# A third of sixteen scan states whose input product is made by GpSimd and whose decay lies in PSUM

## What was changed

State 4 joins states 8 and 12 in OWNS. It no longer has a spread by TensorE or an input product by VectorE; it has a load of b_row, a product by GpSimd into own_in and a decay in PSUM. OWN_LOADS are the states at which SyncE issues the three loads, OWN_INPUTS those behind whose product GpSimd makes the three inputs: behind states 1, 5 and 9, where before it was 4 and 8. In `ahead`, the order of ScalarE's decays, states 4 and 5 change places: 5 is made at state 1, and 4 at state 2. The split of B on GpSimd stays.

```diff
-OWNS = (8, 12)
+OWNS = (4, 8, 12)
 PLAIN = NS - len(OWNS)
...
-        OWN_LOADS, OWN_INPUTS = ((2, 8), (4, 8))
+        OWN_LOADS, OWN_INPUTS = ((0, 5, 9), (1, 5, 9))
...
-                ahead = {0: (1, 2), 1: (3, 4), 2: (5,)}
+                ahead = {0: (1, 2), 1: (3, 5), 2: (4,)}
                 ahead.update({s: (s + 2,) for s in range(4, NS - 2) if s != 9})
```

## What the kernel has to compute

```python
h = jnp.exp(dt_t[..., None] * A) * h + (dt_t * u_t)[..., None] * B_t[:, None, :]
y_t = jnp.einsum('bds,bs->bd', h, C_t)
```

## The kernel as it stood

| | us |
|---|---|
| median of 3 runs | 3963.67 (3961.84 to 3963.87) |
| the profiled execution | 3957.71 |
| its span | 3955.9 |
| DVE busy | 3664.2 (93%) |
| PE busy | 3467.3 (88%) |
| POOL busy | 3371.5 (85%) |
| ACT busy | 2411.1 (61%) |

### Its profile

The page is one execution under the profiler, slowest core; times in us unless marked ns, Lnnn a source line. Parts: engine busy times, 40 slices in busy tenths (PEclk is TensorE's granted clock), DMA queues, the critical chain, the costliest instruction groups (busy, mean ns, idle before and its releaser), DMA issues.

```text
span 3955.9 us, 38768 instructions
## 1 busy us (share of the span) xinstructions
PE 3467.3 (88%) x9107; PEld 1335.9 (34%) x9264; DVE 3664.2 (93%) x2518; ACT 2411.1 (61%) x2532; POOL 3371.5 (85%) x1738
## 2 busy tenths in 40 slices
PE   4889988898888898998988999889898888987888
PEld 2333333333333333333333333333333333332222
DVE  4999999999999999999999999999999999995556
ACT  3444444454676667766666766667766667754665
POOL 4999999999999999999999999999999999991000
PEclk9999999999999999999999999999999999998999
DMA  5556566556555655655656666656666656652322
GB/s 172 197 201 202 197 201 208 190 191 201 186 193 188 203 194 202 206 199 199 205 195 201 203 200 200 203 195 201 201 204 197 203 199 197 202 191 99 115 97 95
DMA packets 268649, 745.07 MB, mean 188 GB/s; under 512 B 58048, under 2 KB 76224, under 8 KB 268448
## 3 DMA queue, kind: packets, MB, share of 16 engines
q1 hardware_dynamic: 268576, 744.22, 56.9%
HBM read 687.79 MB, written 22.74 MB: 180 GB/s over the span
## 4 chain that ended last, share of the span: by engine, by line
PE 35%; POOL 27%; issue 17%; DVE 8%; ACT 7%; DMA 4%; SPq 2%; POOLq 1%; ACTq 0%; DVEq 0%
PE psum L1108 21%; POOL prod L643 15%; PE psum L1128 5%; PE psum L1096 3%; DVE hst L1413 3%; POOL dtu L680 3%; POOL y L685 3%; DVE psum L1400 2%; POOL dt L673 2%; DMA b_cols<-bc_rows 2%; PE psum L1312 2%; DMA bc_rows<-rows 2%; ACT dA L791 2%; PE psum L1301 1%; POOL b_parts L664 1%
## 5 line engine op out<-in xcount | busy, mean ns | idle before, releaser
L643 POOL TENSOR_TENSOR prod<-hst,c_sb 128x1024 f32<-128x1024 f32 x1024 | 2391.2, 2354 | 117.8 <-PE psum L1108 101.1
L1108 PE MATMUL psum<-prod,ident 128*128 128x512 f32 x4096 | 2013.0, 615 | 242.3 <-POOL prod L643 239.9
L1413 DVE TENSOR_TENSOR_SCAN hst<-dA,psum 128x1024 f32<-128x1024 f32 x896 | 2048.4, 2286 | 28.9
L1108 PEld LDWEIGHTS psum<-prod,ident 128*128 128x128 f32 x4096 | 748.7, 192 | 1112.3 <-issue 552.9
L1400 DVE TENSOR_TENSOR psum<-dtu,psum 128x1024 f32<-128x1024 f32 x896 | 1083.2, 1209 | 39.2 <-PE psum L1096 33.2
L791 ACT ACTIVATE dA<-dt,wpost 128x1024 f32<-128x1024 f32 x672 | 754.1, 1144 | 213.4 <-DVE hst L1413 168.5
L1096 PE MATMUL psum<-bcp,select 128*128 128x512 bf16 x1635 | 508.8, 385 | 139.5 <-DVE hst L1413 116.3
L1128 PE MATMUL psum<-xin,wpre 128*128 128x512 f32 (+1 forms) x960 | 395.1, 615 | 19.9 <-DMA xin<-R 12.3
L1096 PEld LDWEIGHTS psum<-bcp,select 128*128 128x128 bf16 x1792 | 153.1, 99 | 716.8 <-issue 427.8
L835 ACT ACTIVATE raw<-psum 128x512 f32<-128x512 f32 x128 | 69.5, 595 | 387.4 <-PE psum L1128 387.4
L655 POOL TENSOR_TENSOR own_in<-dtu,b_row 128x1024 f32<-128x1024 f32 x128 | 302.7, 2365 | 0.6 <-DMA b_row<-bc_rows 0.4
(11 more groups left out here) (159 smaller groups left out, 2653.7 us busy)
## 6 DMA issues: line engine op xcount, KB each, us to landing
c_sb<-bc_rows SPq DMA_DIRECT2D x1024, 512.0 KB, 4.0
b_row<-bc_rows SPq DMA_DIRECT2D x128, 512.0 KB, 4.9
gbc<-gate_rows SPq DMA_DIRECT2D x64, 512.0 KB, 7.6
xin<-stage SPq DMA_DIRECT2D x192, 128.0 KB, 3.5
wpre<-wall_dram_m SPq DMA_DIRECT2D x48, 322.0 KB, 5.2
xin<-R SPq DMA_DIRECT2D x64, 128.0 KB, 3.8
bc_rows<-rows SPq DMA_DIRECT2D x64, 128.0 KB, 4.1
wpre<-wall_dram_m SPq DMA_DIRECT2D x16, 386.0 KB, 4.5
```

The lines of the kernel that those rows point to most:

```text
L643: nc.gpsimd.tensor_tensor(prod[g_par(s)][:], hst[s % 4][:], c_sb[s % 4][:], ALU.mult).then_inc(ph.prod, 1)
L1108: i = nc.tensor.matmul(ypsum[:, h, :], ident[:], prod[g_par(s)][:, h * HL:(h + 1) * HL], start=(s == 0), stop=(s == NS - 1))
L1413: nc.vector.tensor_tensor_scan(hst[s % 4][:], dA[s % 4 if q.m1 else q.par][:], bbc_flat[g_par(s)], 0.0, ALU.mult, ALU.add).then_inc(ph.sca ...
```

## On the chip

Slower: a run takes 1.4% more time than it did.

The changed kernel takes 4022.09 us (median of 4, 4016.47 to 4023.28) against 3963.77 us before (4 runs, 3961.84 to 3965.74): ratio 1.0144, 95% interval 1.0127 to 1.0162, so 58 us slower. The forecast was 4010 us with a range of 3985 to 4055 us.

The account below looks back on a forecast made before the run. VectorE and GpSimd were both nearly full in the scans, and GpSimd was to become the limit. 3964 us plus 38 us for the last six layers and 8 us for the first two gave about 4010 us, range 3985 to 4055 us.

Parts of the forecast that it names:

- the end moves from VectorE to GpSimd: In the scans, GpSimd's work rises to 54.6 us a scan, above the present 54.1 us, so GpSimd becomes the limit.
- VectorE's saving of 77 us: One 1.2 us input product less on VectorE in each of 64 scans, gained only if VectorE stays the limit.
- the new product fills GpSimd's wait for TensorE's sum: Right behind state 1's product, own_in's product takes up most of GpSimd's wait before state 2's product, 1.46 us in one scan.
- The size of the step: Added time per scan: 0.8 us in the last six layers (38 us), 0.5 us in the first two (8 us).

## Looking back

### Why the prediction was right, and what it had too small

The main cause is GpSimd's one added product per scan, 64 in all. Put alone into the kernel before, as a product that nobody reads and with nothing taken from VectorE, it brought 3960.62 us to 4013.8 us, 53 us; the whole change took 58 us. Made small in the changed kernel, on 8 of its 1024 columns, it gave back some 30 us (3992.42 us), and 39 us where the inputs of states 8 and 12 also had their old places (4011.5 to 3972.2 us). By the trace of 2500 us of scans, GpSimd's busy time per scan rose from 52.24 to 54.64 us and its idle time fell from 1.9 to 0.6 us.

- **That the end moves from VectorE to GpSimd.** Right. GpSimd is busy 2472.26 of 2500 us in the scans, and VectorE, which was nearly full, now waits 88.9 us there before its input products, against 14.5 us.
- **That VectorE's saving of 77 us counts only while VectorE is the limit.** The condition is right, and the saving stayed unseen even without the full product on GpSimd. With the added product cut to 8 of its 1024 columns and the inputs of states 8 and 12 at their old places, VectorE still had one product less and the kernel took 3972.2 us, 12 us more than before. The trace reads it so: the kernel before had two limits near each other, VectorE's own work and GpSimd's work plus its wait for TensorE at state 2's product. That wait was 1.46 us in one scan of the kernel before and is 1.76 us in that run. Taking work from VectorE leaves the second limit where it is. That this wait alone holds the run up was not isolated: VectorE also waits there 36.1 us in 2500 us for ScalarE's decays, and no run put the old order of the decays back or left out the third load. Nor did all of the 77 us reach VectorE's own busy time. In the changed kernel it fell by 39 us over the run, from 3664.2 to 3625.2 us; its logs step, the part of dt's computation that VectorE does once a scan, went from a mean of 1412 to 1812 ns, which is some 26 us in 64 scans.
- **That the new product fills GpSimd's wait for TensorE's sum.** Right. That wait went from 71.5 to 8.5 us in 2500 us of scans. The place matters: the unread product put behind state 13 instead of state 1 took 4171.08 us, 210 us more than before, as TensorE then idled 2.20 us behind it and brought the next spread of B late. Its scans took 56.1 to 56.3 us where the sum of state 14's product ran at full clock, and 57.6 us or more where it ran at the lower one.
- **The size of the step, 0.8 us for each of the 48 scans of the last six layers and 0.5 us for each of the first 16, 46 us in all.** Too small by 12 us. Measured from one gated y of GpSimd to the next, a scan became 1.0 us longer in the last six layers and 1.04 us in the first two, and 0.96 us over all 63 steps, 60 us; the parts ahead of the first and behind the last took 1.5 us less. In the last layers the idle time that was to be won back was overstated: in their last 43 scans GpSimd idled 1.68 us, not 1.9 us, and 0.33 us of it remained, close to the 0.3 us forecast. In the first layers GpSimd idled 3.5 us a scan before and 1.9 us after, where the forecast implies 1.5 us, and its work rose by 2.6 us where 2.4 us had been put.
- **What the forecast left out: the later places of the inputs of states 8 and 12.** It put them at nothing without a reason. In the kernel before, these places alone cost 38 us (3998.58 us), not far from what the forecast gave the whole change. The granted clock then falls to 0.55 for one sum in most scans, but scans without that fall took as long (median 54.57 against 54.66 us, and 53.8 us in the kernel before). The time lies on VectorE, in a longer logs step (1412 to 1737 ns) and in waits for spreads of B (13.4 to 26.9 us in 2500 us). In the changed kernel these places cost little: with the old ones it took 4011.5 us, a ratio of 1.0122 (1.0104 to 1.014) against 1.0144 (1.0127 to 1.0162). The two intervals overlap, so the 10 us between the medians are likely and not certain; that the granted clock comes back, 0.978 against 0.96, is plain. Both costs are not added up, as VectorE has time to spare once GpSimd is the last.

So the answer to where VectorE's saving went is: nowhere on the path. With the unread product and no saving the kernel before was 53 us slower; with the real product, the saving and the old places it was 51 us slower.

### What to carry to other kernels

When work moves from the fullest engine to the next one, first add the moved instruction to the other's busy time per iteration and compare it with the present period: here 52.2 + 2.4 us against 54.1 us settled the sign. A saving on the fullest engine is worth something only if no second chain, with its waits counted in, has nearly the same period; here GpSimd's 52.2 us of work and 1.5 us of wait for TensorE filled a scan of 54.1 us nearly as far as VectorE did, and a product less on VectorE gained nothing. And when an instruction is put into an engine's order, look at who waits behind it: the same 2.36 us cost 53 us in a gap and 210 us outside one.

### What had not been expected of the hardware

The lengths of two waits did not settle whether the granted clock fell, and its fall did not settle whether time was lost. In front of the sum of state 10's product TensorE idled about 1.5 and 0.7 us in most scans of the kernel before, and in 17 of the 41 scans from the 22nd to the 62nd the four matmuls of that sum took 2.8 to 3.7 us, in the others 1.98 us. With waits of about 2.65 and 1.05 us in the changed kernel it was 36 of 41. Neither kernel's scans were longer for this slow sum alone. With the unread product behind state 13, where a slow sum of state 14's product held up the next spread of B, a scan was 1.5 us longer for it.

The second thing is a price that moves with who runs beside whom: VectorE's logs step, which reads two SBUF tensors, took at least 1212 ns in the scans of the kernel before and at least 1697 ns in those of the changed kernel, mean 1412 against 1812 ns, with the same shapes. One such step in the kernel before with GpSimd's instructions beside it, and one in the changed kernel:

```profile
2000.59 1.21 DVE L1420 SCALAR_TENSOR_TENSOR logs<-raw,logs 128x1024 f32<-128x1024 f32 x1
2000.72 1.36 POOL L664 TENSOR_TENSOR b_parts<-b_cols,b_parts 128x128 bf16<-128x128 f32 x1
...
2035.30 2.37 POOL L655 TENSOR_TENSOR own_in<-dtu,b_row 128x1024 f32<-128x1024 f32 x1
2037.02 1.73 DVE L1420 SCALAR_TENSOR_TENSOR logs<-raw,logs 128x1024 f32<-128x1024 f32 x1
2037.60 1.30 POOL L663 CAST b_parts<-b_cols 128x128 bf16<-128x128 f32 x1
```

In the changed kernel 62 of the 64 steps begin while a product of GpSimd over 128x1024 runs, and every one of them ends 1.08 to 1.32 us behind the end of that product: here the product ends at 2037.67 us and the step at 2038.75. The other two took 1.22 us. In the kernel before 44 begin so, with the same 1.08 to 1.32 us, and 20 do not, or begin in the product's last 0.06 us, and took 1.21 to 1.35 us. So the step waits for GpSimd's product and then takes its own time. The other way round it is GpSimd that is held: its small instruction of 128x128 took 1.36 and 1.30 us beside the step, while the median of those away from it is 0.43 us. The Trainium skill, in "GPSIMD Engine Reference", section "Specifications", says that GpSimd's SBUF interface is shared with VectorE, with contention for instructions of VectorE that have two SBUF inputs. The trace agrees, by the rows above. It is where GpSimd's product stands that counts, and not how full GpSimd is: with the inputs of states 8 and 12 alone at the later places, GpSimd had as much work as before, and the step still took 1737 ns.
